# Low halves of late weights in 24 pieces and beta additions in eight, at other steps of GpSimd's order

### What is the reference?

```python
for l in range(3):
    scores = si[:, :, None] + sj[:, None, :] + attn_b[l]          # si, sj = x @ attn_w[l]
    attn = softmax(where(mask, leaky(scores), -inf))
    h = layernorm(x + einsum('bij,bjd->bid', attn, x), g1[l], beta1[l])
    ff = gelu(h @ W1[l] + b1[l]) @ W2[l] + b2[l]                  # W1: 256x1024, W2: 1024x256
    x = layernorm(h + ff, g2[l], beta2[l])
# outside: x_total = x_before + x (so beta2[2] can be added to x_before early)
```

### What was edited?

The twelve low halves of W2[1], W1[2] and W2[2] (128x512 each) become 24 of 128x256, and the two beta additions (128x1024 each) become eight of 128x256. Each piece has a step of stream 0 (weights) or of its own stream (beta) in two lists; the casts of the three blocks have steps as well. The first block's pieces and cast come at steps 23 to 29 (before: cast at 24, pieces at 30 to 33), the second's cast at 24 and pieces at 37 to 49 (before: 34 and 40 to 43), the third's cast at 69 and pieces at 71 to 88 (before: 68 and 76 to 79). The beta additions stood behind step 45 of each stream; they are now at steps 32 to 41 of stream 0 and 38 to 68 of stream 1. `ORDER` is as before.

```diff
+LATE_CASTS_AT = (23, 24, 69)
+LATE_SPLITS_AT = (23, 25, 26, 27, 27, 29, 29, 29, 37, 40, 41, 41, 43, 46, 46, 49, 71, 74, 74, 76, 77, 79, 84, 88)
+BETA_AT = ((32, 34, 35, 41), (38, 56, 60, 68))
...
-        PIECES = [(W_TAIL, 2)] + [(blk, c) for blk in (W_UP, W_DOWN) + LATE
-                                               for c in range(4)]
+        HALVED = LATE[1:]
+        PIECES = [(W_TAIL, 2)] + [(blk, c) for blk in (W_UP, W_DOWN, W_UP + 1) for c in range(4)] \
+            + [(blk, c) for blk in HALVED for c in range(8)]
...
         def piece(blk, c):
-            return WH[:, blk, c * 512:c * 512 + 512], WL[:, blk, c * 512:c * 512 + 512], \
-                SLOT[blk][:, c * 512:c * 512 + 512]
+            n = 256 if blk in HALVED else 512
+            return WH[:, blk, c * n:c * n + n], WL[:, blk, c * n:c * n + n], SLOT[blk][:, c * n:c * n + n]
...
-                def shift_x(s):
-
-                    pool.wait_ge(g2_ready, 32)
-                    pool.wait_ge(y_ready[s], NT * 2)
-                    nc.gpsimd.tensor_tensor(X[s][:, :, :], X[s][:, :, :],
-                                            beta2_bc[:, L1N - 1, :].unsqueeze(1).to_broadcast([P, NT, D]), ALU.add)\
+                def add_beta(s, t):
+
+                    if t == 0:
+                        pool.wait_ge(g2_ready, 32)
+                        pool.wait_ge(y_ready[s], NT * 2)
+                    nc.gpsimd.tensor_tensor(X[s][:, t, :], X[s][:, t, :], beta2_bc[:, L1N - 1, :], ALU.add)\
                         .then_inc(shifted, 1)
...
-                def late_weights(s, l):
-
-                    for i in range(len(forward_steps)):
-                        if (s, l, i) == (0, 0, 0):
-                            pool.wait_ge(sT_ps, LAST_TILE)
-                            cast_block(W_DOWN + 1, 0, W2[1])
-                        if (s, l, i) == (0, 0, 10):
-                            pool.wait_ge(pv_done, NT * GROUPS)
-                            pool.wait_ge(o_lo[1], 2)
-                            cast_block(W_UP + 2, 0, W1[2])
-                        if (s, l, i) == (0, 1, 0):
-                            cast_block(W_DOWN + 2, 0, W2[2])
-                        for blk, at in ((W_DOWN + 1, (0, 0, 6)), (W_UP + 2, (0, 0, 16)), (W_DOWN + 2, (0, 1, 8))):
-                            if (s, l) == at[0:2] and 0 <= i - at[2] < 4:
-                                split(blk, i - at[2])
+                def late_weights(k):
+
+                    if k == LATE_CASTS_AT[0]:
+                        pool.wait_ge(sT_ps, LAST_TILE)
+                        cast_block(W_DOWN + 1, 0, W2[1])
+                    if k == LATE_CASTS_AT[1]:
+                        pool.wait_ge(pv_done, NT * GROUPS)
+                        pool.wait_ge(o_lo[1], 2)
+                        cast_block(W_UP + 2, 0, W1[2])
+                    if k == LATE_CASTS_AT[2]:
+                        cast_block(W_DOWN + 2, 0, W2[2])
+                    for at, (blk, c) in zip(LATE_SPLITS_AT, PIECES[-3 * 8:]):
+                        if at == k:
+                            split(blk, c)
+
+                def woven(s):
+                    for k, _ in enumerate(later(s)):
+                        if s == 0:
+                            late_weights(k)
+                        for t in range(NT):
+                            if BETA_AT[s][t] == k:
+                                add_beta(s, t)
                         yield
...
-                        yield from late_weights(s, l)
+                        yield from idle(len(forward_steps))
                         norm(s, 3 + 2 * l)
-                        if l == 0:
-                            shift_x(s)
...
-                weave(later, heads)
+                weave(woven, heads)
...
-                        dve.wait_ge(shifted, s + 1)
+                        dve.wait_ge(shifted, STREAMS * NT)
```

### What did one profiled run look like?

The page is one execution under the profiler, slowest core; times in us unless marked ns, Lnnn a source line. Parts: engine busy times, 40 slices in busy tenths (PEclk is TensorE's granted clock), DMA queues, the critical chain, the costliest instruction groups (busy, mean ns, idle before and its releaser), DMA issues. The chain is left out here.

```text
span 444.2 us, 7622 instructions; the slowest of 8 cores (436.4 to 444.2 us)
## 1 busy us (share of the span) xinstructions
PE 377.4 (85%) x2674; PEld 241.3 (54%) x2674; DVE 317.4 (71%) x911; ACT 248.2 (56%) x452; POOL 105.2 (24%) x126
## 2 busy tenths in 40 slices
PE   6887999999898199968848999948999998999585
PEld 5442242353236177735637666637676674758473
DVE  5896764626427955686699779689926839879877
ACT  2424456544961583533827655676655545765785
POOL 4330240323200233470225160032310202020100
PEclk9998999999999589996969999988999999999999
DMA  7457969652000040522000400000000000000002
GB/s 216 141 115 188 274 109 268 65 171 96 0 1 2 0 48 1 110 38 91 1 0 2 49 0 1 1 1 0 3 1 0 1 1 1 1 0 1 3 0 96
DMA packets 22661, 23.34 MB, mean 53 GB/s; under 512 B 7120, under 2 KB 18528, under 8 KB 22368
## 3 DMA queue, kind: packets, MB, share of 16 engines
q1 hardware_dynamic: 18288, 19.57, 16.0%
q0 software_dynamic: 4208, 3.28, 6.0%
q10 hardware_dynamic: 128, 0.02, 0.0%
HBM read 22.96 MB, written 3.15 MB: 59 GB/s over the span
## 5 line engine op out<-in xcount | busy, mean ns | idle before, releaser
L1702 DVE TENSOR_TENSOR arena<-g_full,arena 128x512 f16<-128x512 f32 x48 | 35.2, 739 | 46.1 <-ACT g_full L1381 24.1
L1381 ACT ACTIVATE arena<-U,b_col 128x512 f16<-128x512 f32 x48 | 33.0, 687 | 57.5 <-PE U L437 46.8
L418 POOL TENSOR_TENSOR rstd<-ve,minus_half 128x4 f32<-128x4 f32 x20 | 21.6, 1078 | 156.5 <-DVE mean_neg L557 156.3
L435 PE MATMUL Y<-weights_hi,arena 128*128 128x256 f16 x192 | 52.9, 276 | 4.9 <-DVE arena L1702 4.9
L1242 ACT ACTIVATE arena<-U 128x512 f32<-128x512 f32 x64 | 36.0, 596 | 36.7 <-PE U L825 36.1
L437 PE MATMUL Y<-weights_hi,arena 128*128 128x256 f16 x192 | 52.9, 276 | 0.0
L436 PE MATMUL Y<-weights_lo,arena 128*128 128x256 f16 x192 | 52.9, 276 | 0.0
L435 PE MATMUL G<-arena 128*128 128x256 f16 x160 | 44.9, 280 | 4.4 <-DVE arena L1660 2.0
L1048 PE MATMUL P<-ident,probs 128*128 128x128 f32 x160 | 26.2, 296 | 24.4 <-DVE arena L1649 16.0
L436 PE MATMUL G<-arena 128*128 128x256 f16 x160 | 44.8, 280 | 0.0
L437 PE MATMUL G<-arena 128*128 128x256 f16 x160 | 44.7, 279 | 0.0
(11 more groups left out here) (272 smaller groups left out, 916.0 us busy)
## 6 DMA issues: line engine op xcount, KB each, us to landing
arena<-in_L_gnn_W SPq DMA_DIRECT2D x5, 1024.0 KB, 7.7
weights_hi<-in_L_gnn_W POOLq DMA_DIRECT2D x6, 512.0 KB, 9.2
qk_parts<-arena SPq DMA_DIRECT2D x8, 256.0 KB, 5.8
arena<-qk_parts SPq DMA_DIRECT2D x12, 128.0 KB, 3.6
x<-in_x SPq DMA_DIRECT2D x2, 512.0 KB, 7.6
z<-in_adj SPq DMA_DIRECT2D x1, 1024.0 KB, 9.8
probs<-in_adj SPq DMA_DIRECT2D x1, 1024.0 KB, 7.0
mask_self<-in_L_gnn_W SPq DMA_DIRECT2D x1, 1024.0 KB, 14.4
```

What stands on the lines that cost most here:

```text
L418: nc.gpsimd.tensor_tensor(rstd[:, s, :], ve[:, s, :], minus_half[:, :], ALU.pow)\
L435: nc.tensor.matmul(dst, ah, bh, start=start, stop=False, skip_group_check=True)
L1381: nc.scalar.activation(dst, U[c % 2][:, :], ACT.Gelu, bias=b1_col[:, l, c:c + 1]).then_inc(g_ready[s], 1)
L1702: v.tensor_tensor(GL[:, c % RING, :], G32[:, c % 2, :], GH[:, c % RING, :], ALU.subtract)\
```

### What were the times without the change?

| What | Value |
|---|---|
| time, median of 3 | 445.91 us (445.84 to 446.53) |
| the profiled execution's own time | 445.84 us |
| its span (slowest core, core 3) | 444.2 us (the 8 cores: 436.4 to 444.2) |
| PE busy | 377.4 us (85%) |
| DVE busy | 317.4 us (71%) |
| ACT busy | 248.2 us (56%) |
| POOL (GpSimd) busy | 105.2 us (24%) |
| mean granted clock of TensorE, core 3 | 0.957 |

### What happened to the run time?

Faster: a run takes 1.3% less time than it did.

The changed kernel took 1.3% less time: the ratio to the kernel before is 0.987 (95% interval 0.9833 to 0.9906), which is 5.8 us of 445.91, or 440.1 us. The ratio leaves out six of the ten executions, as they are over 1.5% above the fastest, though neither die shows a lower clock in them and only single cores are late (slowest core 441.9 to 443.0 us, median core 434.7 to 438.5). The range given was 434.5 to 443.0 us around 438.5.

What follows compares the result with a forecast made beforehand. Around 190 to 205 us VectorE, with GpSimd beside it, was taken as the bound. Savings of 4.9, 2.8 and 1.6 us made 9.3; less 1.9, 7.4 us, forecasting 438.5 us, range 434.5 to 443.0.

Steps and rivals of the forecast that it cites:

- Four pieces and a beta addition hold stream 0's dots, power and multiplication: Around 190 to 205 us: dots 2.85, wait 1.0, multiplication about 2.0, less 1.0, give 4.9 us; steady clock about 2.8 more.
- The pieces are smaller, but the work is the same: Throughout the moved GpSimd operations: same elements in pieces of half or a quarter the size; no work added, only moved.
- Stream 1's dot saves 1.6 us: Stream 1's beta addition no longer holds its first dot, which took 2.02 us: 1.6 us saved.
- The third up block is loaded and cast some 10 us sooner: Second down block finished before stream 1's normalization; five of the third up block's eight pieces should run before 190 us.
- 1.9 us off for pieces that hold VectorE earlier, and for gains absorbed: Deduction of 1.9 us from 9.3: pieces holding VectorE at 166 to 186 us, and gains absorbed by later waits.
- The way to slower: Third down block's first piece awaits a late cast ahead of stream 1's second-layer normalization; with a clock dip, about 448 us.

### Why was the prediction right, and what it mis-sized?

The kernel became 1.3% faster (interval 0.9% to 1.7%), about 440.1 us from 445.9, where 438.5 was forecast. By the median of all ten executions, 443.6 us, the gain is only 0.5%, and that median lies above the range of 434.5 to 443.0; over twenty executions of the changed kernel it is 442.3. The main cause is the one forecast: GpSimd's low halves of the third up block no longer lie under stream 0's dot products and ahead of its power at the end of the first layer. The stretch from the end of stream 0's first layer to that of stream 1's fell from 28.2 us (median of eight cores, up to 31.9) to 23.9 on every core. Neither half of the change gained time alone. With only the weights moved and halved, that stretch was 25.0 us and the median core took 438.0 us where it had been 441.6, but the kernel took 448.5 us beside 447.2, since each of its six executions had a core at 443.2 us or over; in the profiled one that core had reached the region late (153.8 us) and had a long dot, of which more below. The beta additions alone stand under the third point.

- *Four pieces and a beta addition hold stream 0's dots, power and multiplication; clearing them saves 4.9 us, and 2.8 more as the clock holds.* Right on the core it was read from, where the stretch fell from 31.9 to the 23.9 us that all cores now take: 8.0 us against 7.7. Of that, the dots, the wait and the multiplication gave 5.3 by the rows of the slowest cores, against 4.9. On the median core the stretch gained 4.3, and on the cores where the cast had landed early before the change (pieces from 186.1 us on core 0, from 192.0 on core 3, the slowest) 1.8 to 1.9. So the sum was right for the core that was worst before, while the time is set by whichever core is worst afterwards. With 190 to 200 us filled (9.06 us busy), the granted clock at 200 to 210 us was 1.00, the 2.4 GHz level throughout, where it had been 0.66 behind a gap. The Trainium skill, page "SBUF — State Buffer", section "Who interferes with whom", says that a VectorE operation with both inputs in SBUF contends with GpSimd's reads; the dots here have both inputs there, and this case's 1.37 against 0.42 us agrees.
- *The pieces are smaller, but the work is the same.* Right in giving size no share: with twelve whole pieces at the moved steps the ratio was 0.990 over four executions, the same stretch 23.9 us.
- *Stream 1's dot saves 1.6 us.* Right: 2.02 to 0.42 us, and the stretch from the end of stream 1's first layer to stream 0 ahead of its second feed-forward part fell from 18.2 to 16.8. With the beta additions alone moved, that was nearly all that was gained (446.2 us beside 447.2), because on the slowest core the multiplication then waited 5.01 us for the power behind the late pieces.
- *The third up block is loaded and cast some 10 us sooner, so most of its pieces run before 190 us.* Right: five of eight ran at 183.8 to 188.8 us on the slowest core.
- *1.9 us off for pieces that hold VectorE earlier, and for gains absorbed.* This is the term mis-sized. On five of eight cores nothing was lost there: the stretch from stream 0 to stream 1, each ahead of its first feed-forward part, took 21.6 to 22.0 us (before 21.6 to 22.5). On the other three one dot of constants (a `beta2` vector with an attention vector) took 4.96 to 4.98 us instead of 0.42; on the slowest, TensorE stood idle 4.35 us and ran at a mean granted clock of 0.81 in the 10 us behind, and the three cores lost 1.3 to 7.2 us in that stretch against the median before. The time is that of the slowest core, so one such core in eight sets it: the profiled execution's other cores ended at 434.5 to 436.6 us, the two worst at 438.0 and 439.5. That the time still came near 438.5 is in part luck: the slowest core after the change had reached the region at 149.4 us and the slowest before at 152.7, so that 3.3 us of the difference between their spans (444.2 and 439.5 us) are a matter of arrival; of the rest, 7.5 were lost where the long dot lies, 8.0 and 1.3 gained in the two stretches named above, and 0.3 lost at the end. The prediction set short pieces against gaps of VectorE, and did not look at what starts while the cast is issued.
- *The way to slower: the third down block's first piece, ahead of stream 1's second normalization, waits for its cast.* The delay did not happen: on the slowest core GpSimd waited 4.95 us for the cast, and its power for the normalization still came 2.51 us after the piece.

What causes the long dot is shown by three runs: it starts while GpSimd issues the cast's DMA with a row of pieces right behind. With the cast issued behind all eight pieces no dot took over 0.90 us, and the kernel took 439.8 us (ratio 0.9857). With three beta additions added to the seven pieces behind the issue the dot grew from 4.96 to 7.00 us, the sum forecast for it, and the kernel lost its whole gain (446.9 us beside 446.3). With three whole pieces behind the issue it was 3.83. In the five profiles with the issue between pieces, 40 cores, ten dots started inside the issue (0.51 to 0.61 us after its start) and all ten were held to the end of GpSimd's row of operations; none of the other dots was. With the beta additions alone moved, a dot that started 0.27 us ahead of a row of two whole pieces, with no issue before them, took 0.42 us. The start inside the issue isn't the whole condition, though. A subtraction of VectorE, also with both inputs in SBUF, started inside it eight times: once it was held over three pieces (4.00 us), seven times it took 0.69 to 1.29 us. What tells these apart is not shown. The total price is less exact: the kernel with the cast behind the pieces and the changed one have overlapping intervals, though the first had no core above 439.5 us in four executions, and the second had one at 440.4 to 443.1 us in 12 of 20.

Open stays why cores reach this region 149 to 157 us into the program; a spread is there without the change too (149.7 to 153.9 us in its profile), and passes to the end undiminished.

### What carries over to other kernels?

Before moving GpSimd work, list what VectorE reads from two SBUF tensors at the new place as well as at the old one, and look at all cores: the slowest one shows the largest gain and not the next bottleneck. Keep a DMA that GpSimd issues at the end of a row of its operations. Where a background block has to land before a moment that is dear, start its load and cast sooner; cutting it into smaller pieces added nothing that showed (ratio 0.990 with whole pieces, 0.987 with halved ones).

### What did the runs show of the hardware?

- A VectorE dot with both inputs in SBUF that meets a running row of GpSimd operations gets in between two of them: it takes 0.42 us alone, 0.89 us beside pieces of 128x256, 1.37 to 1.38 beside pieces of 128x512. The Trainium skill, page "SBUF — State Buffer", section "SBUF: two separate sides", has the shared ports as a lock held for a whole instruction, which would make the wait one piece long; these rows agree.
- If the dot starts while GpSimd issues a DMA (0.75 us), it isn't let in between the operations that follow: 3.83 us with 3.39 us of them, 4.96 with 4.42, 7.00 with about 6.5. It had started 0.16 to 0.25 us ahead of the first of them. By that rule of the Trainium skill it would have waited for one instruction at most; here the measurement decides, and the dot was held for three, seven and ten. A subtraction with both inputs in SBUF that started in the issue was held so in one case of eight (4.00 us over three operations of 3.38; the other seven 0.69 to 1.29 us).
- While it was held, the pieces themselves ran at full pace: seven in 4.42 us on core 6, against 5.57 us on core 2, where dots got in between.
